# A fused gated cross-attention and FFN kernel: a new order ahead of the experts, and a last FFN product with features on partitions

## The edit

Ahead of the experts:
- SP's queue: W1 of expert 0 is loaded before its W2, l1w comes in four loads (wk first, then wq, wv, wo), wk's is issued only after `early` and the second load of x have landed; the load of 512 single elements is gone, and the store of `b1rows` is issued by ScalarE.
- b1's row for expert 0 comes from four transposes on TensorE (into PSUM, one row), which ScalarE copies.
- The copy of xT for chunk 1 goes from VectorE to ScalarE, the copy of wT for chunk 1 from ScalarE to VectorE, W1's low part of expert 0 from GpSimd to VectorE; `fold_rows(0)` waits until chunk 1 is normalised.
- The orders of TensorE, VectorE and ScalarE around these steps are rewritten; six fill matmuls go.

In the last FFN:
- `xq` of half 0 is shared by VectorE and ScalarE (256 columns each, from two banks); `gsx` goes to GpSimd; `hmx` is zeroed earlier.
- GpSimd's units are 2 and 4 in place of 1 and 3, and VectorE's order of `hidden` and `largest` changes.
- The down product takes the weights as the stationary side and 512 tokens as the moving side, a chunk of I at a time as it is clipped, so features lie on partitions; the scale is then one number per partition (128x1), applied by ScalarE on the way out of PSUM (256 tokens at a time); TensorE transposes back, and VectorE adds to `xs` from PSUM.

The core of the diff (cut):

```diff
-        H_POOL = (1, 3)
-        H_DVE = (0, 2, 4, 5)
+        H_POOL = (2, 4)
+        H_DVE = (0, 1, 3, 5)
...
-            load_expert(0)
-            b1_0 = late_at["b1T"][0]
-            eng.dma_start(vot_row[:, 0:F].rearrange("a (f p) -> a f p", p=P),
-                          late[:, b1_0:b1_0 + FT].rearrange("p (a f) -> a f p", a=1), allow_slow_non_contiguous=True).then_inc(
-                              s["b1_loaded"], 16)
-            eng.dma_start(l1w[:, 0:2 * INNER], l1w_in[:, 0:2 * INNER]).then_inc(s["l1wa_loaded"], 16)
+            eng.dma_start(w1r[:, 0, :], experts[0, 0:1, 0:F].broadcast_to([P, F])).then_inc(s["raw_loaded0"], 16)
+            eng.dma_start(raw[:, 0, 0:F], experts[0, :, 0:F]).then_inc(s["raw_loaded0"], 16)
+            eng.wait_ge(s["early_loaded"], 16)
+            eng.wait_ge(s["x_loaded1"], 16)
+            eng.dma_start(l1w[:, INNER:2 * INNER], l1w_in[:, INNER:2 * INNER]).then_inc(s["l1wk_loaded"], 16)
+            eng.dma_start(raw[:, 0, F:], experts[0, :, F:]).then_inc(s["w2_loaded"], 16)
+            eng.dma_start(l1w[:, 0:INNER], l1w_in[:, 0:INNER]).then_inc(s["l1wa_loaded"], 16)
...
-            eng.wait_ge(s["b1_evac"], 1)
-            eng.dma_start(b1_dram, b1rows[:]).then_inc(s["b1_stored"], 16)
             eng.wait_ge(s["b1_stored"], 16)
...
+            eng.wait_ge(s["xn_ready"], 2)
             fold_rows(0)
-            low1(0)
             inv_rms(0)
...
+            eng.wait_ge(s["xt_ready"], 2)
+            eng.activation(xT[:, 256:512], ps[:, 1, 0:256], ACT.Copy).then_inc(s["xt_evac1"], 1)
             exps(0)
-            eng.wait_ge(s["b1t_ready"], 1)
-            eng.activation(b1rows[:], ps[0:E * FT, 2, 2 * P:3 * P], ACT.Copy).then_inc(s["b1_evac"], 1)
             exps(1)
...
-            place_b1(0)
+            eng.wait_ge(s["w1_folded"], 1)
+            eng.wait_ge(s["b1r_ready"], 1)
+            eng.activation(raw[0:1, 0, 0:F], ps[0:1, 1, :], ACT.Copy).then_inc(s["b1_placed"], 1)
             high1(0)
-            high2(0)
             squares(0)
-            wt_evac(1)
+            prep_evac(1)
+            eng.wait_ge(s["b1t_ready"], 1)
+            eng.activation(b1rows[:], ps[0:E * FT, 2, 2 * P:3 * P], ACT.Copy).then_inc(s["b1_evac"], 1)
             squares(1)
-            prep_evac(1)
             prep_evac(2)
+            eng.wait_ge(s["b1_evac"], 1)
+            eng.dma_start(b1_dram, b1rows[:]).then_inc(s["b1_stored"], 16)
...
+            eng.wait_ge(s["whi_ready"], 1)
+            eng.tensor_tensor(w1lo[:, 0, :], raw[:, 0, 0:F], w1hi[:, 0, :].bitcast(F32), ALU.subtract).then_inc(s["w1_split"], 1)
             residual1(0)
             stats1(0)
...
-            eng.tensor_scalar(xq[0], ps[:, 0, :], sxi[:], MAGIC, ALU.mult, ALU.add).then_inc(s["qf_d"], 1)
-            eng.tensor_scalar(gsx[:], wsc[:, 0:6], sx[:], None, ALU.mult)
-            eng.memset(hmx[:], 0.0)
+            eng.tensor_scalar(xq[0][:, 0:2 * P], ps[:, XQB[0], 0:2 * P], sxi[:], MAGIC, ALU.mult, ALU.add).then_inc(s["qf_d"], 1)
...
+            def down_quantised(u, fill):
+                half, it = divmod(u, IT)
+                rows = P if it < 2 else ILAST
+                eng.wait_ge(s["hqb_ready"], u + 1)
+                last = mm(ps[:, half, :], wdT[0:rows, it, :], hqb[0:rows, it, half * HT:(half + 1) * HT], it == 0, it == IT - 1)
+                if it == IT - 1:
+                    last.then_inc(s["dn_ready"], 1)
+                keep_running(fill, GUB + 1)
...
+            for half in range(2):
+                eng.wait_ge(s["dn_ready"], half + 1)
+                for q in range(2):
+                    t = slice((2 * half + q) * 2 * P, (2 * half + q + 1) * 2 * P)
+                    eng.activation(oT[:, t], ps[:, half, 2 * q * P:2 * (q + 1) * P], ACT.Copy, scale=sdgs[:]).then_inc(
+                        s["o_ready"], 1)
...
             for half in range(2):
-                eng.wait_ge(s["dn_ready"], half + 1)
-                o = otmp[:, HTILE * half:HTILE * (half + 1), :]
-                eng.tensor_tensor(o, ps[:, half, :].rearrange("p (t d) -> p t d", d=D),
-                                  sdgs[:].unsqueeze(1).broadcast_to([P, HTILE, D]), ALU.mult).then_inc(s["o_ready"], 1)
-
-                eng.wait_ge(s["o_ready"], half + 1)
-                xh = xs[:, HTILE * half:HTILE * (half + 1), :]
-                eng.tensor_tensor(xh, xh, o, ALU.add).then_inc(s["out_ready"], 1)
+                for q in range(2):
+                    eng.wait_ge(s["ot_ready"], 2 * half + q + 1)
+                    xh = xs[:, HTILE * half + 2 * q:HTILE * half + 2 * (q + 1), :]
+                    eng.tensor_tensor(xh, xh, ps[:, OUTB[half][q], 0:2 * P].rearrange("p (t d) -> p t d", d=D), ALU.add).then_inc(
+                        s["out_ready"], 1)
```

More of the change, by code:

```diff
@@ L260, in build @@
         XMB, HMB, WDB = 5, 0, 2
+        OUTB = [(4, 5), (6, 7)]
+        XQB = [0, 4]
         HQ_DVE, HQ_POOL = 0, 4
@@ L624, in _ @@
             prep_evac(N_A + 3)
+            eng.wait_ge(s["w2_loaded"], 16)
+            high2(0)
             high_input(0)
             high_input(1)
+            input_copy(0)
             prep_evac(N_VT)
-            input_copy(0)
             input_copy(1)
@@ L706, in _ @@
                     eng.wait_ge(s["sl_ready"], u + 1)
-                    eng.activation(hq[:, it, half * HT:(half + 1) * HT], ps[:, 2 * (u % 3) + GUB + 1, :], ACT.Copy,
-                                   scale=gsx[:, 3 + it:4 + it]).then_inc(s["hu_ready"], 1)
+                    eng.activation(hq[0:rows, it, half * HT:(half + 1) * HT], ps[0:rows, 2 * (u % 3) + GUB + 1, :], ACT.Copy,
+                                   scale=gsx[0:rows, 3 + it:4 + it]).then_inc(s["hu_ready"], 1)
             eng.wait_ge(s["shi_ready"], 1)
@@ L1475, in _ @@
             eng.wait_ge(s["sd_evac"], 1)
-            sd_step = step(eng.tensor_scalar(sdgs[:], sdg[:], sh[:], None, ALU.mult))
+            eng.tensor_scalar(sdgs[:], sdg[:], sh[:], None, ALU.mult).then_inc(s["sdc_ready"], 1)
             eng.wait_ge(s["shi_ready"], 1)
```

165 lines of the change are left out of this document (95 added, 70 removed).

## The computation

```
x = x + tanh(g_xattn[0]) * diff_attention(norm(x), ctx)          # two heads, softmax0 - lambda * softmax1, rms norm, Wo
x = x + tanh(g_ffn[0])   * experts(norm(x))                      # 8 experts, F = 512, top-p gates: relu(x W1 + b1) W2 + b2
x = x + tanh(g_xattn[1]) * attention(norm(x), ctx, mask)         # 16 heads of 64
x = x + tanh(g_ffn[1])   * quantised_ffn(norm(x))                # I = 352
# quantised_ffn
xq = round(x / s) clipped, s = sigmoid(clip_x) * max|x| / 127          # one scale for the whole tensor
h  = silu(xq Wg) * (xq Wu)                                             # weights quantised row by row
h  = round(h / sh) clipped, sh = sigmoid(clip_down) * max|h| / 127     # one scale for the whole tensor
y  = (h Wd_q) * sh * sd                                                # sd: one scale per output feature
```

## Baseline

| | |
|---|---|
| runs of the kernel | 173.3 us median (172.98 to 173.54) |
| the profiled execution's own time | 173.02 us |
| its span | 171.3 us |
| busy, of the span | TensorE 156.9 us (92%), VectorE 132.0 (77%), ScalarE 102.4 (60%), GpSimd 63.4 (37%) |
| ahead of the experts | 0 to 23.9 us |
| expert loop | 23.9 to 143.9 us |
| last FFN and the store | 143.9 to 171.3 us |

### One profiled run, no edit

How to read it: one execution, slowest core, us unless ns; L and a number is a source line. 1 busy time by engine, 2 the same in 40 slices (tenths; PEclk the granted TensorE clock), 3 DMA queues, 4 the chain that set the end, 5 groups by cost and what they waited for, 6 DMA issues and landing times.

```text
span 171.3 us, 2691 instructions
## 1 busy us (share of the span) xinstructions
PE 156.9 (92%) x875; PEld 127.5 (74%) x876; DVE 132.0 (77%) x320; ACT 102.4 (60%) x286; POOL 63.4 (37%) x75
## 2 busy tenths in 40 slices
PE   5999899999999989999999999999999999959860
PEld 5677787768887857778878877688887988838850
DVE  2577878995785699995797879878964786878894
ACT  2367688766957657658466449998426162248140
POOL 3224478577176988251000163030070421305100
PEclk9999999999999999999999999999999999999995
DMA  5789416813787331100000511010110000000004
GB/s 143 232 258 302 191 35 227 237 48 149 166 276 232 106 147 62 40 21 0 2 2 24 183 45 61 0 61 4 63 40 21 0 0 4 2 0 0 0 4 122
DMA packets 8408, 15.04 MB, mean 88 GB/s; under 512 B 1559, under 2 KB 3767, under 8 KB 8138
## 3 DMA queue, kind: packets, MB, share of 16 engines
q1 hardware_dynamic: 7962, 14.64, 26.5%
q10 hardware_dynamic: 432, 0.23, 0.5%
HBM read 14.29 MB, written 0.57 MB: 87 GB/s over the span
## 4 chain that ended last, share of the span: by engine, by line
PE 49%; DVE 22%; DMA 10%; ACT 7%; POOL 4%; issue 3%; SPq 3%; DVEq 0%; ACTq 0%
PE ps L726 45%; DMA l1w<-in_l1w 5%; DVE hlo L1320 4%; PE ps L723 4%; DMA raw<-in_experts 4%; ACT hhi L636 2%; DVE hmx L1451 2%; POOL raw L373 1%; DVE xn L1140 1%; DVE kvo L1494 1%; ACT raw L506 1%; DVE dif L1215 1%; POOL w2lo L382 1%; DVE stats L1130 1%; DMA gates_dram<-xT 1%
## 5 line engine op out<-in xcount | busy, mean ns | idle before, releaser
L1320 DVE SCALAR_TENSOR_TENSOR hlo<-ps,hhi 128x512 fp32r<-128x512 f32 x64 | 43.7, 686 | 19.9 <-ACT hhi L636 19.6
L636 ACT ACTIVATE hhi<-ps 128x512 fp32r<-128x512 f32 x64 | 37.9, 599 | 31.4 <-PE ps L726 30.8
L726 PE MATMUL ps<-xhi,w1hi 128*128 128x512 f32 x64 | 30.1, 471 | 0.9 <-DVE hlo L1320 0.7
L726 PE MATMUL ps<-hlo,w2hi 128*128 128x512 f32 x64 | 25.4, 396 | 0.0
L726 PE MATMUL ps<-hhi,w2lo 128*128 128x512 f32 x64 | 25.3, 395 | 0.0
L726 PE MATMUL ps<-hhi,w2hi 128*128 128x512 f32 x64 | 25.2, 393 | 0.0
L726 PE MATMUL ps<-xhi,w1lo 128*128 128x512 f32 x64 | 25.1, 392 | 0.0
L726 PE MATMUL ps<-xlo,w1hi 128*128 128x512 f32 x64 | 25.1, 392 | 0.0
L361 POOL TENSOR_TENSOR rstd<-ve,mhalf 128x2 f32<-128x2 f32 (+1 forms) x12 | 8.8, 737 | 38.3 <-DVE ve L1135 38.3
L726 PE MATMUL ps<-ident 128*128 128x64 f32 x118 | 16.0, 286 | 2.1 <-POOL ident L387 1.7
L726 PEld LDWEIGHTS ps<-ident 128*128 128x128 f32 x118 | 15.6, 206 | 2.8 <-POOL ident L387 1.7
(11 more groups left out here) (189 smaller groups left out, 293.9 us busy)
## 6 DMA issues: line engine op xcount, KB each, us to landing
raw<-in_experts SPq DMA_DIRECT2D x8, 512.0 KB, 5.6
G<-gates_dram SPq DMA_DIRECT2D x16, 256.0 KB, 3.4
w1r<-in_experts SPq DMA_DIRECT2D x8, 256.0 KB, 4.5
l1w<-in_l1w SPq DMA_DIRECT2D x2, 1024.0 KB, 8.9
l1w<-in_ffnw SPq DMA_DIRECT2D x1, 560.0 KB, 3.5
early_sb<-in_early SPq DMA_DIRECT2D x1, 333.0 KB, 3.5
xs<-in_x SPq DMA_DIRECT2D x2, 128.0 KB, 2.8
out<-xs SPq DMA_DIRECT2D x2, 128.0 KB, 1.8
```

What stands on the lines that cost most here:

```text
L636: eng.activation(hhi[:, n % 4, :], ps[:, UPB[n % 3], :], ACT.Relu).then_inc(s["hi_ready"], 1)
L726: return eng.matmul(dst, lhsT, rhs, start=start, stop=stop)
L1320: eng.scalar_tensor_tensor(hlo[:, n % 4, :], ps[:, UPB[n % 3], :], 0.0, hhi[:, n % 4, :].bitcast(F32), ALU.max, ALU.subtract).then_inc(s[" ...
```

## Forecast, written ahead of the run

The prediction took chains of waits ahead of and behind the expert loop as the bound. Terms -0.6, -0.45, -0.45, -0.05 and -0.45 sum to -2.0 us, giving 171.0 by the profile, 171.3 by the median, stated as 171.1; range 170.3 to 172.4.

## On the chip

The edit saved 0.67% of the run time.

The change took **172.1 us** (median of 6 runs, 171.83 to 172.18) against 173.4 for the kernel before beside it (172.98 to 174.22): ratio 0.9933, 95% interval 0.9908 to 0.9958. Run once more on another chip it gave 0.9913 (0.9881 to 0.9944). So it is faster by 0.7 to 0.9%; 171.1 was forecast, and the range of 170.3 to 172.4 holds the time. The ratios in this document leave out executions more than 1.5% above the fastest of their kernel (two of twelve in run 2, four of twelve in run 6, one of twelve in run 7, three of twelve in run 9, at most one of the kernel before on each chip), while medians and clocks are of all executions.

The account below looks back on a forecast made before the run.

Parts of the forecast that it names:

- Head, -0.6: Ahead of the experts: a shorter wait chain starts `up(0)` 0.6 us sooner, between 0 and 0.9.
- Key products at 11.7 with no wait: Ahead of the experts: TensorE starts key products at 11.7, not 13.54, no longer waiting for l1w; a sign of being right.
- eight in a row: Ahead of the experts: eight exponentials, 0.3 us apart without the b1 copy between, start near 10.2 and end at 12.6.
- Passes to the end whole: Expert loop: everything starts from `up(0)`, so all of the head's 0.6 us counts at the end.
- w1lo, 0.3 given back: Ahead of `residual1(0)`: W1's low part, new on VectorE, costs 0.3 us of the head's gain, at most 0.8.
- xq, -0.45: Last FFN: halving VectorE's columns and moving gsx to GpSimd saves 0.45 us, bounds 0.3 and 0.5.
- Six units, -0.45: Last FFN, first silu to joint maximum: the new order saves 0.45 us, bounds 0 and 0.6.
- Scale, -0.05: Last FFN: `sdgs` shrinks from 128 columns to one, saving 0.05 us.
- Down product, -0.45: Last FFN, last clip to last addition: 2.2 us in place of 2.65; bounds from 0.3 slower to 0.6 faster.
- The head gives nothing: Rival, chance 0.22: w1lo on VectorE and GpSimd's rms exclude each other ahead of the first residual; time 171.6 us.
- The down product gains nothing: Rival, chance 0.1: more hand-overs, and TensorE's clock falling before the last matmul and transposes; time 171.8 us.
- The slower rival: Rival, chance 0.06: b1's rows, stored later by ScalarE, land late and hold up `place_b1(1)`; 3.4 us lost, 174.5 us.

Follow-up runs that it names:

- run 2: Kernel before with only the change's last FFN, its old order ahead of the experts kept: 173.73 us, ratio 0.9988.
- run 6: Changed kernel with the old down product and eight fill matmuls in the waits for the clips: 174.02 us, ratio 0.9990.
- run 7: Changed kernel with VectorE's order ahead of the experts altered in three places (both wT copies earlier, W1's low part between the xlo steps): 172.92 us, ratio 0.9957.
- run 9: Kernel of run 7 with GpSimd's second low part and fold made to wait for W1's low part: 172.44 us, ratio 0.9941.
- run 11: Changed kernel without the four fill matmuls between its down products: 172.77 us, ratio 0.9970.
- run 10: Kernel of run 9 with ten more fills in the last FFN and first output transposes behind the last down products: 172.29 us, ratio 0.9940.
- run 4: Changed kernel with W1's low part of expert 0 back on GpSimd, behind the fold: 171.79 us, ratio 0.9892.
- run 3: Changed kernel with the down product of the kernel before (tokens on partitions), without the old fills: 172.39 us, ratio 0.9941.
- run 5: The changed kernel again, unedited, ten executions: 172.13 us, ratio 0.9913.
- run 1: Kernel before with every edit ahead of the experts and the old last FFN: 172.84 us, ratio 0.9963.

## Afterwards

### Why the prediction was right or wrong

The direction and the range were right; the likeliest time was 1.0 too low, and the time lies outside the 170.5 to 171.7 that the forecast itself was given. By its steps:

- **Head, -0.6.** The profile gave -0.16, the steps give the forecast. "Key products at 11.7 with no wait", `attend(0)` at 13.8, `attend(1)` at 15.6, `up(0)` at 23.1 to 23.5: in run 6 they stand at 11.54, 13.86, 15.70 and 23.20, in run 11 `up(0)` at 23.13. In the change's own profile TensorE did `scores(1)` in 1.23, and all of this comes 0.5 later. What failed is the step "eight in a row": chunk 1's exponentials could begin only at 11.78, behind the maximum of `scores(1)`. (wk itself landed at 12.0, not 10.5, though the load of single elements was gone and the loads moved 193 GB/s from 8 to 9 us where they had moved 59; behind the maximum that cost nothing.) Under the wait for the load the pace of `scores(1)` cost nothing; with the load gone it is what is late next, and it was not priced. The prediction read the granted clock of 1.00 as full pace from the start, which it was not. When TensorE reached full pace decides the size: -0.16 compares a profile of before that had it from 10.52 with one of the change that had it from 11.13, and the change's head with an early rise (9.91 in run 6, 9.69 in run 11) stands 0.7 to 0.8 under before. No profile has the old head with a late rise. The weight load of the key products waited 0.22 for wk, one of the forecast's signs of being wrong, and it cost nothing.
- **"Passes to the end whole"**: right, 0.16 at `up(0)`, 0.20 behind the loop. Runs 9 and 10 show the limit: where GpSimd's steps at the loop's start move, the loop takes 0.3 to 0.7 back.
- **w1lo, 0.3 given back**: over-priced. From `attend(1)` to `up(0)` it is 7.50 against 7.45, and run 4 gives 0.10 for undoing it.
- **xq, -0.45**: -0.2. The copy of 256 columns took 0.48, not 0.42, the chain waits 0.10 for ScalarE's half, and the clip behind it took 0.44. The lower bound, -0.3, was too sure. The sign "first gate product 0.45 sooner after `sxi`" reads 0.44 in the rows, but before's row lacks one of its six gate products; the first silu is 0.16 sooner after `sxi` (2.53 to 2.37).
- **Six units, -0.45**: -0.32. The chain runs through fills and gate products of units 3 and 4 (154.02, 1.65 long) to the fifth silu at 155.70 and GpSimd's product, whose end at 158.45 frees the last two maxima; the layout, which had only the other three engines, has them 0.1 sooner.
- **Scale, -0.05**: 0.08 sooner at the first rounding, and nothing at the last clip.
- **Down product, -0.45**: -0.15 against the profile of before, -0.47 against the old product at half clock (run 3). Two hand-overs were mis-sized: the first half's transposes stand ahead of the last two products (run 10, which moves them, has 2.29 for the 2.2 forecast), and ScalarE's copies take 0.47, not 0.37.
- **Rivals.** "The head gives nothing" for the cause it names falls with run 4: VectorE and GpSimd do exclude each other (0.58 for 0.19, and run 7's 1.52 and 1.73), as the Trainium skill has it (SBUF — State Buffer, Who interferes with whom), but the second residual's own chain hides it. "The down product gains nothing", by the clock falling in it, is what run 11 makes of it, and what the change's fills prevent in 14 of its 16 executions (six of six, and eight of ten in run 5). The slower rival falls: the store landed in 2.4, and `place_b1(1)` came at 25.23, straight behind the first relu.
- **The sum against one profile.** The ledger says 0.8, the medians 1.3 to 1.4. The prediction added 0.3 for the profiled execution being under the median, and let it stand. That difference was at least in part the change's to take: before, an execution's time hangs on when l1w lands (0.66 in run 2) and on whether the clock falls before the second half's products (0.3). The first no longer bears on `up(0)`, the second is rare (two of ten in run 5), and the spread of before, 1.2 over six executions and 3.3 over 33, is 0.4 over six and 1.9 over ten. A third candidate is how late TensorE reached full pace in both profiles of the change. How the missing half microsecond divides between the three was not measured apart; run 1, the head alone, gained 0.43 by the medians where its profile shows 0.2, at a clock no better than before's. No term of the sum holds that half microsecond, and by the ledger's 0.8 alone the time would be 172.6, outside the range: that the range holds it is in part luck.

### What to carry to other kernels

Before summing against one profile, ask which of its waits vary between executions: a load that just lands on time and a clock that just holds are worth the difference to a bad execution, not what the profile shows. When a wait is removed, price the work that it hid at its worst pace, and when an operation moves to another engine, look at what the other of VectorE and GpSimd does in that microsecond. Where TensorE idles near the end, a few fills can decide more than the product's form: some 0.6 us here for four, by the medians. And compare two profiles only where TensorE reached full pace at like times.
